# The attention pipeline five steps deep behind the scores instead of eight

## The diff under test

The second layer norm's normalisation, transpose and router product move into the residual's step (-3). The copy to pay and the choice of experts with its row counts move to -4, row numbers and stores to -5, and the last step is 68 instead of 71. GpSimd does the row numbers at the start of its step instead of after the reciprocal square root. ScalarE normalises xn2 after the second copy of the transposed probabilities; before, it did so at the head of its step. TensorE transposes xn1 and xn2 between the first eight products with the values and the last two, instead of ahead of all ten. VectorE takes the reciprocal first and reduces the row numbers after the variance. The expert stage and the sum are untouched.

```diff
@@ -149,7 +149,7 @@
...
         prow = sb("prow", [P, 2, TOPK, E])
-        dest = sb("dest", [P, 2, TOPK], U32)
+        dest = sb("dest", [P, UNROLL, TOPK], U32)
         ustri = sb("ustri", [P, P], BF16)
...
@@ -285,18 +285,18 @@
...
         FIRST, LOOP0 = -UNROLL, 3 * UNROLL
-        attend = Plan(NB, UNROLL, FIRST, LOOP0, NB - 2 * UNROLL, NB + 7)
+        attend = Plan(NB, UNROLL, FIRST, LOOP0, NB - 2 * UNROLL, NB + 4)
         experts = Plan(TILES, 16, -16, 16, (TILES - 4) // 16 * 16, TILES + 2)
...
             pa_done: (-1,), pb_done: (-1,), pc_done: (-1, -2), pa_copied: (-1,), pb_copied: (-1,), pc_copied: (-1, -2),
-            xt_done: (3, -4), xt_copied: (3, -4), pv_done: (-1,), wo_done: (-2, -6), rden_done: (-2,), onorm_done: (-2,),
-            x1_done: (-3,), wo_taken: (4, -7), bn1_done: (4,), bn2_done: (-3,), mv_done: (4, -3), var_done: (4, -3), shift_done: (4, -3),
-            rstd_done: (4, -3), xn1_done: (3,), xn2_done: (-4,), pay_done: (-5,), max8_done: (-6,), ix8_done: (-6,),
-            m8_kept: (-6,), pick_done: (-6,), row8_done: (-7,), prow_done: (-7,), next_done: (-7,), dest_done: (-8,),
-            tok_done: (-8,), high_done: (2,), qh_done: (1,), low_done: (2,), kh_done: (2,), kl_done: (1,), vbd_done: (1,),
+            xt_done: (3, -3), xt_copied: (3, -3), pv_done: (-1,), wo_done: (-2, -4), rden_done: (-2,), onorm_done: (-2,),
+            x1_done: (-3,), wo_taken: (4, -5), bn1_done: (4,), bn2_done: (-3,), mv_done: (4, -3), var_done: (4, -3), shift_done: (4, -3),
+            rstd_done: (4, -3), xn1_done: (3,), xn2_done: (-3,), pay_done: (-4,), max8_done: (-4,), ix8_done: (-4,),
+            m8_kept: (-4,), pick_done: (-4,), row8_done: (-5,), prow_done: (-5,), next_done: (-5,), dest_done: (-5,),
+            tok_done: (-5,), high_done: (2,), qh_done: (1,), low_done: (2,), kh_done: (2,), kl_done: (1,), vbd_done: (1,),
...
@@ -448,6 +448,15 @@
...
                         constants_of_routing()
+                    if s.has(-5):
+                        k = s.par(-5)
+                        need(pool, s, wo_taken)
+                        need(pool, s, next_done, -1)
+                        pool.tensor_tensor(out=row8[:, k, :], in0=lrt[:, s.par(0), 1, :], in1=nextrow[:, :], op=ALU.add).then_inc(row8_done, 1)
+                        need(pool, s, row8_done)
+                        pool.tensor_tensor(out=prow[:, k, :, :], in0=pick[:, k, :, :],
+                                           in1=row8[:, k, :].unsqueeze(1).to_broadcast([P, TOPK, E]), op=ALU.mult).then_inc(prow_done, 1)
                     if s.has(1):
...
@@ -469,31 +478,18 @@
...
                         pool.tensor_tensor(out=shift[:, k, :], in0=neg_mean[:, k, :], in1=rstd[:, k, :], op=ALU.mult).then_inc(shift_done, 1)
-                    if s.has(-7):
-                        k = s.par(-7)
-                        need(pool, s, wo_taken)
-                        need(pool, s, next_done, -1)
-                        pool.tensor_tensor(out=row8[:, k, :], in0=lrt[:, s.par(0), 1, :], in1=nextrow[:, :], op=ALU.add).then_inc(row8_done, 1)
-                        need(pool, s, row8_done)
-                        pool.tensor_tensor(out=prow[:, k, :, :], in0=pick[:, k, :, :],
-                                           in1=row8[:, k, :].unsqueeze(1).to_broadcast([P, TOPK, E]), op=ALU.mult).then_inc(prow_done, 1)
-                        need(pool, s, prow_done)
-                    if s.has(-8):
-                        need(pool, s, pay_done, -3)
-                        tok = pay[:, s.slot(-8), :, D:D + 1].bitcast(U32).rearrange("p k a -> p (k a)")
+                    if s.has(-5):
+                        need(pool, s, pay_done, -1)
+                        tok = pay[:, s.slot(-5), :, D:D + 1].bitcast(U32).rearrange("p k a -> p (k a)")
                         pool.tensor_tensor(out=tok, in0=tok, in1=turn_add[:, :], op=ALU.add).then_inc(tok_done, 1)
...
                         need(pool, s, tok_done)
-                    if s.has(-7):
                         pool.tensor_tensor(out=nextrow[:, :], in0=nextrow[:, :], in1=lrt[:, s.par(0), 2, :], op=ALU.add).then_inc(next_done, 1)
-                    if s.has(-8):
                         for c in range(TOPK):
                             pool.indirect_dma_start(out=expert_in[:, :],
-                                                    out_offset=bass.IndirectOffsetOnAxis(ap=dest[:, s.par(-8), c:c + 1], axis=0),
-                                                    in_=pay[:, s.slot(-8), c, :], in_offset=None).then_inc(scat[s.slot(-8)], 16)
+                                                    out_offset=bass.IndirectOffsetOnAxis(ap=dest[:, s.slot(-5), c:c + 1], axis=0),
+                                                    in_=pay[:, s.slot(-5), c, :], in_offset=None).then_inc(scat[s.slot(-5)], 16)
...
@@ -523,14 +519,6 @@
...
                         act.activation(gains[:, :], gains[:, :], ACT.Tanh).then_inc(const_act, 1)
-                    if s.has(-4):
-                        need(act, s, shift_done, -1)
-                        need(act, s, xt_done, -2)
-                        need(act, s, pay_done, -1)
-                        k = s.slot(-1)
-                        act.activation(xn2[:, s.par(-4), :], rows(x_all, s, -4), ACT.Identity, bias=shift[:, k, 1:2],
-                                       scale=rstd[:, k, 1:2]).then_inc(xn2_done, 1)
                     if s.has(3):
...
@@ -552,10 +540,18 @@
...
                         act.activation(probT[:, 512:1024], ps_bw[:, :], ACT.Copy).then_inc(pb_copied, 1)
+                    if s.has(-3):
+                        need(act, s, shift_done)
+                        need(act, s, xt_done, -2)
+                        need(act, s, pay_done, -1)
+                        k = s.slot(0)
+                        act.activation(xn2[:, s.par(-3), :], rows(x_all, s, -3), ACT.Identity, bias=shift[:, k, 1:2],
+                                       scale=rstd[:, k, 1:2]).then_inc(xn2_done, 1)
                     if s.has(-1) or s.has(-2):
...
                         act.activation(probT[:, 1024:1408], ps_c[:, 0:384], ACT.Copy).then_inc(pc_copied, 1)
-                    if s.has(3) or s.has(-4):
+                    if s.has(3) or s.has(-3):
                         need(act, s, xt_done)
...
@@ -563,19 +559,19 @@
...
                         act.activation(q_high[:, s.par(1), :], kq_high[:, s.par(1), M:], ACT.Copy).then_inc(qh_done, 1)
-                    if s.has(-5):
-                        if s.looped or s.has(-9):
-                            act.wait_ge(scat[s.slot(-9)], (s.turn(-9) + 1) * (TOPK * 16))
+                    if s.has(-4):
+                        if s.looped or s.has(-8):
+                            act.wait_ge(scat[s.slot(-8)], (s.turn(-8) + 1) * (TOPK * 16))
                         need(act, s, xn2_done, -1)
-                        if s.at(5):
+                        if s.at(4):
                             act.wait_ge(const_pool, ROUTING)
-                        act.activation(pay[:, s.slot(-5), :, 0:D], xn2[:, s.par(-5), :].unsqueeze(1).to_broadcast([P, TOPK, D]),
+                        act.activation(pay[:, s.slot(-4), :, 0:D], xn2[:, s.par(-4), :].unsqueeze(1).to_broadcast([P, TOPK, D]),
                                        ACT.Copy).then_inc(pay_done, 1)
-                    if s.has(-6):
+                    if s.has(-4):
                         need(act, s, max8_done)
-                        act.activation(rows(m8_all, s, -6), m8[:, s.par(-6), :], ACT.Copy).then_inc(m8_kept, 1)
+                        act.activation(rows(m8_all, s, -4), m8[:, s.par(-4), :], ACT.Copy).then_inc(m8_kept, 1)
                     if s.has(6):
...
@@ -654,29 +650,31 @@
...
                         last.then_inc(pc_done, 1)
-                    if s.has(3) or s.has(-4):
+                    vb = vbd[:, s.slot(-1), :, :, :]
+                    if s.has(-1):
+                        need(pe, s, pa_copied)
+                        need(pe, s, vbd_done, -2)
+                        for c in range(NC_A):
+                            if c == 4:
+                                need(pe, s, pb_copied)
+                            pe.matmul(ps_o[:, :, 2 * c * VW:2 * (c + 1) * VW], probT[:, c * P:(c + 1) * P],
+                                      vb[:, 0, 2 * c:2 * c + 2, :].rearrange("p h d -> p (h d)").unsqueeze(1).to_broadcast([P, COPIES, 2 * VW]),
+                                      start=(c == 0), stop=False)
+                    if s.has(3) or s.has(-3):
...
                             last = pe.transpose(ps_t[:, 0:P], xn1[:, s.par(3), :], ident[:, :])
-                        if s.has(-4):
+                        if s.has(-3):
                             need(pe, s, xn2_done)
-                            last = pe.transpose(ps_t[:, P:2 * P], xn2[:, s.par(-4), :], ident[:, :])
+                            last = pe.transpose(ps_t[:, P:2 * P], xn2[:, s.par(-3), :], ident[:, :])
```

(105 more changed lines are left out.)

## The computation

```python
x = x + tanh(g_xattn[0]) * xattn(layernorm(x), ctx_768, mask, Wq, Wk, Wv, Wo)
x = x + tanh(g_ffn[0]) * ffn(layernorm(x), Wg, W11, W12, W2)

# xattn: q = x @ Wq, k = ctx @ Wk, v = ctx @ Wv, per head
attn = softmax(where(mask, q @ k.T * hd ** -0.5, max_neg))
out = (attn @ v) @ Wo
# ffn
gate_scores = softmax(x @ Wg)
topk_scores, topk_idx = top_k(gate_scores, 2)
topk_scores = topk_scores / (topk_scores.sum(-1) + 1e-08)
expert_out = (silu(x @ W11[e]) * (x @ W12[e])) @ W2[e]
out = sum over the two chosen of topk_scores * expert_out
```

## Baseline

| | before |
|---|---|
| median of 3 runs, us | 732.61 (729.76 to 734.58) |
| profiled execution, us | 732.98 |
| its span in the trace, us | 731.2 |
| TensorE busy | 629.1 us (86%) |
| VectorE busy | 583.6 us (80%) |
| ScalarE busy | 427.6 us (58%) |
| GpSimd busy | 507.1 us (69%) |
| mean granted TensorE clock | 0.936 |
| VectorE busy in 200 to 300 us | 94.38 us |
| ScalarE busy in 200 to 300 us | 75.19 us |
| GpSimd busy in 200 to 300 us | 78.14 us |

### One profiled run, no edit

One profiled execution on the slowest core, in us unless ns is written; L12 is line 12 of the kernel. 1 busy time (PEld: TensorE's weight loads), 2 busy tenths in 40 slices (PEclk: granted clock), 3 DMA queues, 4 the chain that ended last, 5 costly groups with the idle time before them and its releaser, 6 DMA issues. The chain is left out here.

```text
span 731.2 us, 21569 instructions
## 1 busy us (share of the span) xinstructions
PE 629.1 (86%) x5915; PEld 583.9 (80%) x5916; DVE 583.6 (80%) x1889; ACT 427.6 (58%) x1052; POOL 507.1 (69%) x973
## 2 busy tenths in 40 slices
PE   3999999999999999999999971099999999999300
PEld 2799999999999999999999871099999999998300
DVE  3788999999999999999999942556787778776277
ACT  5467777777777777777777651134444444443064
POOL 5533777777777777777777757448888888878500
PEclk9999999999999999999999985589999999999755
DMA  8900111111111111111110000223333333322199
GB/s 227 292 18 18 39 38 36 37 34 38 38 38 35 35 38 33 38 38 38 35 36 28 25 23 31 67 63 89 86 88 85 85 91 89 87 77 81 33 354 331
DMA packets 60551, 54.76 MB, mean 75 GB/s; under 512 B 9261, under 2 KB 51058, under 8 KB 60512
## 3 DMA queue, kind: packets, MB, share of 16 engines
q1 hardware_dynamic: 44224, 30.18, 14.7%
q0 software_dynamic: 8416, 17.06, 7.0%
q10 hardware_dynamic: 7872, 7.06, 3.4%
HBM read 32.01 MB, written 22.71 MB: 75 GB/s over the span
## 5 line engine op out<-in xcount | busy, mean ns | idle before, releaser
L494 POOL DMA_INDIRECT expert_in<-pay,dest x128 | 130.2, 1018 | 53.3 <-issue 52.5
L968 POOL DMA_INDIRECT expert_out<-ye,to x135 | 135.4, 1003 | 31.1 <-POOL to L964 18.7
L1006 PE MATMUL ps_h<-xeT,w1e 128*128 128x128 f32 x1080 | 146.7, 280 | 0.7 <-DVE w1e L1065 0.3
L1006 PEld LDWEIGHTS ps_h<-xeT,w1e 128*128 128x128 f32 x1080 | 133.5, 195 | 3.5 <-issue 2.6
L677 PE MATMUL ps_ao<-vbd,probT 128*128 128x54 f32 x1024 | 122.9, 273 | 0.0
L677 PEld LDWEIGHTS ps_ao<-vbd,probT 128*128 128x128 f32 x1024 | 119.8, 192 | 1.3
L985 ACT ACTIVATE sg<-ps_h 128x256 f32<-128x256 f32 x135 | 51.9, 384 | 90.7 <-PE ps_h L1006 90.1
L824 DVE TENSOR_TENSOR prob<-ps_s,smax 128x1024 f32<-128x1024 f32 (+1 forms) x128 | 96.4, 794 | 2.2
L1051 DVE TENSOR_TENSOR ff<-sg,ps_h 128x256 f32<-128x256 f32 x135 | 56.8, 421 | 49.2 <-ACT sg L985 35.8
L549 ACT ACTIVATE vkq<-ps_t 128x461 f32<-128x461 f32 x64 | 35.7, 557 | 102.6 <-PE ps_t L632 95.9
L816 DVE TENSOR_REDUCE smax<-ps_s 128x16 f32<-128x1232 f32 x64 | 91.5, 1429 | 2.3 <-PE ps_s L620 2.3
(11 more groups left out here) (146 smaller groups left out, 1518.5 us busy)
## 6 DMA issues: line engine op xcount, KB each, us to landing
xe<-expert_in SPq DMA_DIRECT2D x135, 66.0 KB
yk<-expert_out SPq DMA_DIRECT2D x32, 256.0 KB, 6.0
ctxT<-in_ctx ACTq DMA_DIRECT2D x64, 96.0 KB
out<-x_all SPq DMA_DIRECT2D x16, 256.0 KB, 5.6
expert_out<-ye,to POOLq DMA_INDIRECT x135, 2.3
w_s<-in_L_ffn_W SPq DMA_DIRECT2D x2, 1024.0 KB, 10.5
expert_in<-pay,dest POOLq DMA_INDIRECT x128, 2.4
w_s<-in_L_ffn_W SPq DMA_DIRECT2D x8, 128.0 KB, 5.6
```

Of the source, the lines that this page charges most:

```text
L494: pool.indirect_dma_start(out=expert_in[:, :], out_offset=bass.IndirectOffsetOnAxis(ap=dest[:, s.par(-8), c:c + 1], axis=0), in_=pay[:, s. ...
L968: pool.indirect_dma_start(out=expert_out[:, :], out_offset=bass.IndirectOffsetOnAxis(ap=to[:, s.slot(-3), :], axis=0), in_=ye[:, s.slot(-3 ...
L1006: last = pe.matmul(ps_h[:, s.slot(0), c * P:(c + 1) * P], w1e[:, s.slot(0), c * P:(c + 1) * P], xeT[:, s.slot(0), :], start=True, stop=True)
```

## Measured

The kernel now needs 2.4% more time.

The changed kernel takes 750.92 us (median of 5 runs, 748.37 to 754.91) against 733.8 us before, a ratio of 1.024 with a 95% interval from 1.0211 to 1.027: slower by 17 us.

A forecast was written before the change was run, and what follows sets the result against it. The prediction took TensorE, VectorE and GpSimd as nearly full in a 6.38 us attention step, with a new TensorE-ScalarE loop of 6.6 us. It summed 732.6 - 9 (drain) + 7 (loop) = 730.6 and predicted 730 us, range 719 to 739.

The forecast's parts named there:

- A gain of 9 us: From last residual to table of tiles: three fewer draining steps leave about 12.5 us of the 21.5, a gain of 9.
- No work is removed: Whole kernel: the change takes away no work, only three steps of draining.
- nearly full: Middle of the attention stage, 6.38 us a step: TensorE, VectorE and GpSimd nearly all busy, ScalarE with slack.
- The new loop between TensorE and ScalarE: Attention step: late transposes delay the xt copy, then the next batch's exponential; links together 6.6 us against 6.38.
- I take 0.12 us a step: Attention steps: assumed cost of the TensorE-ScalarE loop, allowing for some overlap; 7 us lost over some 60 steps.
- The strongest way to the other side: Whole kernel: the whole 0.2 us a step appears and the drain gives only 4 us; 732.6 + 12 - 4, about 741 us.
- The other side's reason: Drain: GpSimd's stores, at some 4 us a step, still pace it, so it gives only 4 us.

## Afterwards

### Why the prediction was wrong

The kernel became 17 us slower because each looped attention step grew by 0.48 us, from 6.39 to 6.88 us, which is far more in all than the 9 us that the shorter drain gave back. The main cause is the new place of the two norm transposes on TensorE, behind eight value products instead of ahead of them, with the second norm (xn2) moved on ScalarE to feed them. With these moves alone, and the pipeline eight steps deep as before, a step took 6.79 us and the kernel 757.16 us (1.0322 of before). With the old places and the pipeline shortened by two steps a step took 6.40 us and the kernel 726.42 us (0.9906). The 0.48 us are three costs:

- 0.16 us: the transposes no longer fill a wait. Between the probability transposes and the first value product TensorE has to wait for ScalarE's copy, and the norm transposes used to be done meanwhile. With the moves at the old depth, and the next cost taken away, a step was 6.55 us.
- 0.24 us: q_high, ScalarE's copy of the high part of the next queries. The xt copy, which moves the transposed norms on, waits for the late transposes; ScalarE stands idle 1.07 us for it, and q_high, which is ready to be copied but stands behind it in ScalarE's order, reaches the next scores too late. At the old depth, copying it before xt took the kernel from 757.16 to 740.45 us.
- 0.08 us, directly: the router product waits for the xt copy of its own step. This wait and the one for q_high hide each other: taking away either on the changed kernel gave 0.08 us a step, both together 0.32 us and 17.5 us of time (733.4 us).

Over the two profiled executions, whose spans differ by 22.0 us, the account is: 20.9 us in the 44 steps that run in a loop, 8.2 in the first six steps, 3.8 in the other 13 that are written out around the loop, 1.6 from the last maximum to the last residual, less 10.6 in the drain, less 1.9 in the stages behind it. Some 5 of the 8.2 us are TensorE's clock, which rose late in this one execution (an estimate, worked out in the last section). That leaves about 17 us, and the medians are 17.1 apart.

Point by point:

- "A gain of 9 us" from the drain, the time from the last residual to the table of tiles: right in sum, 9.0 us, and partly by luck. The steps of the last residual and of the one before it grew by 1.4 and 0.2 us, where 2.5 and 1.2 were forecast, and the drain took 11.0 us instead of 21.5.
- "No work is removed", and TensorE, VectorE and GpSimd "nearly full" with slack on ScalarE: between 200 and 300 us of the kernel before, TensorE was busy for 100.00 us and VectorE for 94.38, but GpSimd for 78.14, hardly more than ScalarE's 75.19. With TensorE full, the time of a step is its chain of instructions and waits, and I never added up that chain in its new order. I kept 1.4 us between the probability transposes and the value products, and did not see that the norm transposes, done in that time for nothing, would be paid for elsewhere.
- The new loop between TensorE and ScalarE, 6.6 us against 6.38, with the exponential as its last link: wrong as the limit. In one step of the changed kernel its links take 1.54, 1.71, 0.55, 1.44 and 1.22 us, 6.46 of a step of 6.92 us, and the exponential ended 0.46 us before the transposes that need it began. The late xt copy did bite, but through the small copy next to it (q_high), not the long one at the end. I read ScalarE's order as a sum of durations and did not ask of each instruction behind the delayed one who waits for it first.
- "I take 0.12 us a step": this is the step of the prediction that failed. The longer step was priced at 0.12 us, 7 us in all, for a loop that didn't bind; measured were 0.48 us in the loop, 24.7 us over the last 57 steps, from costs that the sum had put at nothing. The strongest way to the other side, 741 us, used 0.2 us a step for the same loop and was the nearer one, still 10 us short.
- The other side's reason, stores on GpSimd that pace the drain so that it gives only 4 us, didn't come about.

The Trainium skill, Trainium Architecture — The Big Picture, "What this means for kernel authors", says that a matmul on TensorE doesn't block a copy on VectorE unless a semaphore stands between them. The traces show the same for ScalarE: in the run at the old depth with q_high copied first, that copy started at 244.71 us, in the middle of the value products (243.64 to 245.59 us). They also show the other half: in the changed kernel q_high needed nothing from the late transposes, and was held up by the xt copy ahead of it in ScalarE's own order, which waited 1.07 us.

What exactly TensorE's queue does between the end of the late copy and the scores isn't shown. From the end of q_high to the scores' first load it is 0.35 us in three of the four steps of a loop turn and 0.65 us in the first. The longer first step is there only where the router product waits for the xt copy of its own step; in the two kernels where it doesn't and q_high is still late, it is 0.35 us in all four. The rows call part of it issue time.

### What to carry to other kernels

Before an instruction is moved, look at what stood idle around its old place: work that fills a wait costs nothing there and its full time elsewhere. When an engine's instruction is made to wait longer, go through everything behind it in that engine's order and ask who needs it next; the first victim may be a 0.3 us copy whose own inputs are long there. And two waits at one place hide each other, so test them together as well as alone: here 0.08 and 0.08 us made 0.32.

A pipeline can be shortened without a loss in its steps: two of the three steps could go with the places kept, for 7 us.

### What the runs showed of the hardware

TensorE's clock rose at different times in executions whose instructions on TensorE were the same up to the earlier rise. In the profiled execution before, four transposes took 1.06 us at 28.77 us, the next four 0.69 us at 29.62 us, and 0.60 us from 35.06 us on. In the one after, four still took 1.06 us at 39.55 us and 0.60 us only at 47.44 us; the sixteen weight loads of the first eight value products took 3.54 us at 30.68 us, 2.37 us at 41.69 us, where the rise falls, and 1.86 us at 48.74 us. So the lower level, about half the speed by these durations, lasted some 12 us longer. TensorE was busy for all of 25 to 30 us in both. The changed kernel with the router product one step later has the same instructions up to there, and its sixteen loads took 1.86 us already at 30.62 us; its first six steps took 41.8 us against 47.0. From that, about 5 us belong to this execution and not to the change, an estimate; it was the longest of its five runs (754.91 us, with the median at 750.92). The granted clock of the rows doesn't show it. All engines in the window from 30 to 35 us (columns: window and its length in us, then busy time and count of PE, PEld, DVE, ACT, POOL, then granted clock, DMA share and GB/s), before:

```profile
30.00:35.00 5.00, 5.00 (x50) 4.37 (x49) 2.83 (x12) 3.30 (x7) 1.94 (x3) 1.00 1.13 279
```

and after:

```profile
30.00:35.00 5.00, 5.00 (x27) 4.99 (x25) 0.93 (x3) 1.77 (x5) 1.39 (x2) 1.00 1.13 282
```

Half as many loads fill the window, with 1.00 in the clock's column in both. The Trainium skill, TensorE: Matmul & The Clock Gate, "What's actually happening", says that the moment of the rise varies by 500 ns either way and that the same kernel has a different number of slow matmuls from run to run. The starts here agree that it varies; by some 12 us they vary far more than the figure, and here the measurement decides.
